# Five seams of an early-fusion block reordered: identity, picture loads, text powers, first keys, landing waits; 14 shared tiles ahead of the routed ones instead of 15

**Profiler page.** One profiled execution on the slowest core, in us unless ns is written; L12 is line 12 of the kernel. 1 busy time (PEld: TensorE's weight loads), 2 busy tenths in 40 slices (PEclk: granted clock), 3 DMA queues, 4 the chain that ended last, 5 costly groups with the idle time before them and its releaser, 6 DMA issues.

```text
span 1764.5 us, 44546 instructions
## 1 busy us (share of the span) xinstructions
PE 1634.9 (93%) x16177; PEld 1354.1 (77%) x16241; DVE 1343.1 (76%) x2669; ACT 827.6 (47%) x1628; POOL 700.8 (40%) x624
## 2 busy tenths in 40 slices
PE   3589997999999999789999999999999999999997
PEld 2457765666667777478888888999999999998886
DVE  2589997999999899689998877555555555555776
ACT  2245554555555455355644655444444444444332
POOL 2386774666667767442215770000000000000576
PEclk9799998999999999789999999999999999999998
DMA  8411020110100000033444763111111111111465
GB/s 218 109 63 46 22 69 21 45 45 22 40 22 20 21 20 20 21 123 108 161 139 152 252 229 127 62 48 48 48 50 51 48 48 48 48 48 48 144 203 177
DMA packets 101206, 142.55 MB, mean 81 GB/s; under 512 B 9720, under 2 KB 87880, under 8 KB 100680
## 3 DMA queue, kind: packets, MB, share of 16 engines
q1 hardware_dynamic: 92632, 119.06, 21.3%
q0 software_dynamic: 7872, 21.51, 3.7%
q10 hardware_dynamic: 592, 0.44, 0.1%
HBM read 87.62 MB, written 53.36 MB: 80 GB/s over the span
## 4 chain that ended last, share of the span: by engine, by line
PE 43%; DVE 9%; issue 2%; DMA 2%; POOL 1%; ACT 0%; POOLq 0%; DVEq 0%; SPq 0%
PE f_y L1446 7%; PE f_y L1447 7%; PE f_ps L1434 7%; PE f_y L1448 7%; PE f_ps L1435 7%; PE f_ps L1436 7%; DVE f_hl L1621 2%; DVE f_hh L1619 1%; PE f_t L1395 1%; DVE top_r L1064 1%; DVE wr L1710 1%; POOL f_arena L1943 1%; DMA f_arena<-y_rows,slot 1%; DMA out_dram<-f_arena 1%; DVE f_arena L1670 1%
## 5 line engine op out<-in xcount | busy, mean ns | idle before, releaser
L771 POOL TENSOR_TENSOR wr<-wr,head_of 128x1312 f16<-128x1312 f16 x130 | 305.5, 2369 | 125.0 <-DVE wr L838 118.3
L1529 ACT ACTIVATE f_hf<-f_ps,b1T_r,scale_r 128x256 f32<-128x256 f32 x384 | 195.7, 560 | 303.8 <-PE f_ps L1436 303.8
L1943 POOL DMA_INDIRECT f_arena<-y_rows,slot x82 | 86.1, 1050 | 607.9 <-DMA y_rows<-f_out 577.6
L1529 ACT ACTIVATE f_hf<-f_ps,b1T_s,scale_s 128x256 f32<-128x256 f32 (+1 forms) x336 | 168.9, 555 | 216.6 <-PE f_ps L1436 142.0
L1434 PE MATMUL f_ps<-f_xh,wr 128*128 128x256 f16 x768 | 209.4, 273 | 0.2 <-issue 0.2
L1448 PE MATMUL f_y<-wr,f_hl 128*128 x768 | 209.4, 273 | 0.0
L1435 PE MATMUL f_ps<-f_xl,wr 128*128 128x256 f16 x768 | 209.4, 273 | 0.0
L1446 PE MATMUL f_y<-wr,f_hh 128*128 x768 | 209.4, 273 | 0.0
L1447 PE MATMUL f_y<-wr,f_hh 128*128 x768 | 209.4, 273 | 0.0
L1436 PE MATMUL f_ps<-f_xh,wr 128*128 128x256 f16 x768 | 209.4, 273 | 0.0
L1446 PE MATMUL f_y<-w2s,f_hh 128*128 128x256 f16 x656 | 180.9, 276 | 8.4 <-DVE f_out L1651 6.2
(11 more groups left out here) (302 smaller groups left out, 3771.7 us busy)
## 6 DMA issues: line engine op xcount, KB each, us to landing
f_arena<-in_L_ffn_W_r_dram SPq DMA_DIRECT2D x64, 512.0 KB, 5.1
slot_rows<-wr SPq DMA_DIRECT2D x16, 784.0 KB, 3.6
f_rows<-slot_rows SPq DMA_DIRECT2D x48, 256.0 KB, 2.7
y_rows<-f_out SPq DMA_DIRECT2D x48, 256.0 KB
wr<-in_L_ffn_W_s_dram SPq DMA_DIRECT2D x16, 512.0 KB, 4.4
wr<-in_txt_dram SPq DMA_DIRECT2D x2, 2048.0 KB, 13.9
part_rows<-f_out SPq DMA_DIRECT2D x15, 256.0 KB
f_arena<-part_rows SPq DMA_DIRECT2D x15, 256.0 KB, 4.2
```

The source lines that it names most:

```text
L771: last = g.tensor_tensor(kbd[q][:, part], qk[q][:, 1, part].unsqueeze(1).to_broadcast([P, HG, SEQ]), head_of[:].unsqueeze(2).to_broadcast( ...
L1529: last = act.activation(hf[p % 2][:, j2, 0:cols], pair[p][:, j2, 0:cols], ACT.Gelu, bias=bias_of(2 * p + j2), scale=scale[:, 1:2])
```

**Timings so far.**

| what | us |
|---|---|
| median of 3 runs (1763.71 to 1768.22) | 1767.38 |
| the profiled execution, its time | 1766.29 |
| its span | 1764.5 |
| TensorE busy with matmuls | 1634.9 (93%) |
| VectorE / ScalarE / GpSimd busy | 1343.1 / 827.6 / 700.8 |
| mean granted TensorE clock | 0.976 of full |
| TensorE's wait for the front's end (normed rows of batch 0) | 15.1, once |
| TensorE's waits for GpSimd's spread keys | 12.8 in 3, the longest 8.2 |
| TensorE busy from 1740 us to the end of the span (24.5 us) | 11.38 |

**Reference program.**

```python
def reference(x, txt, ...):            # x (32, 3, 96, 96), txt (32, 128, 256), f32
    patches = conv_general_dilated_patches(x, (16, 16), (16, 16), 'VALID')   # 36 patches of 768 a picture
    h = concat([einsum('bnf,fh->bnh', patches, L0_tok_W), txt], axis=1)      # 32 x 164 x 256
    n = layernorm(h)
    q, k, v = n @ Wq.T + bq, n @ Wk.T + bk, n @ Wv.T + bv                    # 16 heads of 16
    h = h + softmax(causal(q @ k.T / 4)) @ v @ Wo.T + bo                     # per head, joined before Wo
    u = layernorm(h)
    xs = rmsnorm(u) * g;   expert(x) = gelu(x @ W1 + b1) @ W2 + b2           # 256 -> 1024 -> 256
    shared = sum of 2 shared experts on every token
    scores = sigmoid(u @ centroids)                                          # 8 routed experts
    routed = sum over the top 2 of (score / sum of scores) * expert
    return h + u + shared + routed
```

**Patch.** It does six things. (1) The block that makes the identity is dropped, and the identity is made by GpSimd inside the front, beside the first loads. (2) The picture comes in six transfers of one band of patches each, not three of two, and the last band is reordered by VectorE (ten lines of sixteen) and ScalarE (six) together. (3) VectorE takes the first patch stage earlier, and the text's powers are raised in two parts (rows 0 to 15, then the rest) between and behind those of the patches; the stores of the patch rows are shared out between the two queues in another way. (4) In attention's first step the high half of the spread keys is made by GpSimd, ahead of the normed rows of batch 1, and the low half by VectorE; the zeros are written a step later. (5) At the end of attention the normed rows of the first two pairs are made before the last residual, and the wait for the landing of the stored rows stands in the next block's queue. (6) 14 shared groups come first and 7 last: the eight experts are split in six tiles, one, two, two, one, one, one.

```diff
...
+FIRST_PAIRS = (0, 1)
+XN_AT = EXPERTS * 4 * HID - TT * D
+def pair_blocks(k):
+    return range(2 * k, min(2 * k + 2, TT))
+def normed_pair(dve, V, xn, k):
+    for t in pair_blocks(k):
+        last = dve.tensor_scalar(xn[:, t, :], V.h2[:, t, :], V.mean[:, t:t + 1], V.ar[:, t:t + 1], ALU.subtract, ALU.mult)
+    return last
...
-        plane_in = [sem(f"plane_in{y}") for y in range(GRID // 2)]
+        plane_in = [sem(f"plane_in{y}") for y in range(GRID)]
...
+        WHOLE, BY_DVE = slice(0, PATCH), 2 * PATCH // 3
+        PARTS_V = [(y, WHOLE) for y in (0, 2, 3, 4)] + [(GRID - 1, slice(0, BY_DVE))]
+        PARTS_A = [(1, WHOLE), (GRID - 1, slice(BY_DVE, PATCH))]
...
-                for n in range(GRID // 2):
-                    own = slice(2 * n * BAND, 2 * (n + 1) * BAND)
-                    sp.dma_start(planes[:, own], x_v[:, own]).then_inc(plane_in[n], 16)
+                for y in range(GRID):
+                    own = slice(y * BAND, (y + 1) * BAND)
+                    sp.dma_start(planes[:, own], x_v[:, own]).then_inc(plane_in[y], 16)
...
-                for stage in (0, 2):
+                for stage, own in enumerate((PLACED[0], PLACED[1][0::2], PLACED[2][0::2])):
                     sp.wait_ge(S["patch_placed"], stage + 1)
-                    for n, a, z in PLACED[stage]:
+                    for n, a, z in own:
                         sp.dma_start(by_line[n, a - n * PLANES:z - n * PLANES, :], h_rows[a % P:a % P + z - a, a // P, :]).then_inc(h_stored, 16)
...
+                g.memset(T["ident"][:], 0.0).then_inc(S["ident_done"], 1)
+                g.wait_ge(S["ident_done"], 1)
+                g.affine_select(out=T["ident"][:], in_=T["ident"][:], compare_op=ALU.not_equal, fill=1.0,
+                                base=0, pattern=[[-1, P]], channel_multiplier=1).then_inc(S["ident_done"], 1)
...
-                for stage, (first, last) in enumerate(STAGES):
-                    c = slice(first, last)
+                def root_patches(stage):
+                    c = slice(*STAGES[stage])
                     g.wait_ge(S["patch_done"], stage + 1)
                     g.tensor_tensor(h_rows[:, c, D + 1], p_rstd[:, c], expo[:, c], ALU.pow).then_inc(S["patch_placed"], 1)
-                g.wait_ge(S["eps_done"], 1)
-                g.tensor_tensor(rstd[:], rstd[:], expo[:], ALU.pow).then_inc(S["root_done"], 1)
+                def root_texts(n, first, last):
+                    c = slice(first, last)
+                    g.wait_ge(S["eps_done"], n)
+                    g.tensor_tensor(rstd[:, c], rstd[:, c], expo[:, c], ALU.pow).then_inc(S["root_done"], 1)
+                root_patches(0)
+                root_texts(1, 0, IN_PIECE)
+                root_patches(1)
+                root_patches(2)
+                root_texts(2, IN_PIECE, NB)
...
-                for n, y in enumerate(range(0, GRID, 2)):
-                    dve.wait_ge(plane_in[n], 16)
-                    dve.tensor_copy(dst[:, y], src[:, y]).then_inc(S["reordered_v"], 1)
+                for y, lines in PARTS_V:
+                    dve.wait_ge(plane_in[y], 16)
+                    dve.tensor_copy(dst[:, y, lines], src[:, y, lines]).then_inc(S["reordered_v"], 1)
                 copies(0, 4)
...
+                n_text = [0]
+                def text_moments(first, last):
+                    c = slice(first, last)
+                    dve.wait_ge(S["bn_done"], n_stats[0])
+                    moments_of(dve, stats[:, c], mean[:, c], rstd[:, c], gap[:, c], S["text_links"], n_text[0])
+                    n_text[0] += 3
+                    dve.tensor_scalar(rstd[:, c], rstd[:, c], 1.0 / D, LN_EPS, ALU.mult, ALU.add).then_inc(S["eps_done"], 1)
...
                 copies(8, 9)
-                texts(7, IN_PIECE)
+                place(0)
                 copies(9, 10)
-                texts(IN_PIECE, IN_PIECE + 2)
+                texts(7, 9)
                 copies(10, 11)
-                place(0)
+                texts(9, IN_PIECE)
+                text_moments(0, IN_PIECE)
                 copies(11, LINES)
-                texts(IN_PIECE + 2, IN_PIECE + 6)
+                texts(IN_PIECE, IN_PIECE + 7)
                 place(1)
+                texts(IN_PIECE + 7, IN_PIECE + 10)
                 place(2)
-                texts(IN_PIECE + 6, BATCH)
-                dve.wait_ge(S["bn_done"], n_stats[0])
-                moments_of(dve, stats[:], mean[:], rstd[:], gap[:], S["links"], 3 * len(STAGES))
-                dve.tensor_scalar(rstd[:], rstd[:], 1.0 / D, LN_EPS, ALU.mult, ALU.add).then_inc(S["eps_done"], 1)
+                texts(IN_PIECE + 10, BATCH)
+                text_moments(IN_PIECE, NB)
...
-                for n, y in enumerate(range(1, GRID, 2)):
-                    act.wait_ge(plane_in[n], 16)
-                    act.activation(dst[:, y], src[:, y], ACT.Copy).then_inc(S["reordered_a"], 1)
+                for y, lines in PARTS_A:
+                    act.wait_ge(plane_in[y], 16)
+                    act.activation(dst[:, y, lines], src[:, y, lines], ACT.Copy).then_inc(S["reordered_a"], 1)
                 copies(0, LINES)
...
-                act.wait_ge(S["patch_placed"], 2)
                 by_line = T["patch_h"].rearrange("(p n) d -> n p d", n=LINES)
-                for n, a, z in PLACED[1]:
-                    act.dma_start(by_line[n, a - n * PLANES:z - n * PLANES, :], h_rows[a % P:a % P + z - a, a // P, :]).then_inc(h_stored, 16)
+                for stage, own in ((1, PLACED[1][1::2]), (2, PLACED[2][1::2])):
+                    act.wait_ge(S["patch_placed"], stage + 1)
+                    for n, a, z in own:
+                        act.dma_start(by_line[n, a - n * PLANES:z - n * PLANES, :], h_rows[a % P:a % P + z - a, a // P, :]).then_inc(h_stored, 16)
...
+                pe.wait_ge(S["ident_done"], 2)
...
-                pe.wait_ge(S["reordered_v"], GRID // 2)
-                pe.wait_ge(S["reordered_a"], GRID // 2)
+                pe.wait_ge(S["reordered_v"], len(PARTS_V))
+                pe.wait_ge(S["reordered_a"], len(PARTS_A))
...
+        def blocks_of(eng, q, part):
+            return eng.tensor_tensor(kbd[q][:, part], qk[q][:, 1, part].unsqueeze(1).to_broadcast([P, HG, SEQ]),
+                                     head_of[:].unsqueeze(2).to_broadcast([P, HG, SEQ]), ALU.mult)
...
-                    pe.wait_ge(S["kbd_ready"], s + 1)
+                    if isinstance(s, int) and s == 0:
+                        pe.wait_ge(S["first_kbd"], 2)
+                    else:
+                        pe.wait_ge(S["kbd_ready"], s)
...
-                        last = g.tensor_tensor(kbd[q][:, part], qk[q][:, 1, part].unsqueeze(1).to_broadcast([P, HG, SEQ]),
-                                               head_of[:].unsqueeze(2).to_broadcast([P, HG, SEQ]), ALU.mult)
+                        last = blocks_of(g, q, part)
...
+                    if isinstance(s, int) and s == 1:
+                        g.memset(V.minus_half, -0.5)
+                        g.memset(zeros[:], 0.0).then_inc(S["zeros_ready"], 1)
...
+                g.wait_ge(S["qk_hi"], 1)
+                blocks_of(g, 0, HI).then_inc(S["first_kbd"], 1)
                 g.wait_ge(S["xt_done"], 1)
                 normed(1)
-                blocks(0, 0)
-                g.memset(V.minus_half, -0.5)
-                g.memset(zeros[:], 0.0).then_inc(S["zeros_ready"], 1)
...
+                    if not live and u == 2:
+                        dve.wait_ge(S["root_done"], 2)
+                        norm_factors(dve, V, GROUP_A, link)
+                        for k in FIRST_PAIRS:
+                            normed_pair(dve, V, T["xn_held"], k).then_inc(T["xn_made"], 1)
...
-                        dve.wait_ge(S["root_done"], 2)
-                        norm_factors(dve, V, GROUP_A, link)
                         statistics(BATCH - 1)
                 x_low(0, 0)
                 qk_low(0, 0)
+                dve.wait_ge(S["qk_lo"], 1)
+                blocks_of(dve, 0, LO).then_inc(S["first_kbd"], 1)
...
-                for par in range(2):
-                    sp.wait_ge(h2_stored[par], 16 * (BATCH // 2))
...
-EARLY = 15
+EARLY = 14
...
-    TWICE = SPLIT + 1
-    assert EARLY == 2 * EXPERTS - 1 and NT % 2 == 0
+    SPLITS = {SPLIT: (0,), SPLIT + 1: (1, 2), SPLIT + 2: (3, 4), SPLIT + 3: (5,), SPLIT + 4: (6,), SPLIT + 5: (7,)}
+    assert list(SPLITS) == list(range(SPLIT, EARLY)) and NT % 2 == 0
     LAST_BLOCKS = TT - BLK * (GROUPS - 1)
-    ITEMS = [EARLY, 0, 1, EARLY + 1, 2, 3, 4, EARLY + 2, 5, 6, EARLY + 3, 7, 8, 9, EARLY + 4, 10, 11, 12, EARLY + 5, 13, 14]
+    ITEMS = [EARLY, 0, 1, EARLY + 1, 2, 3, 4, EARLY + 2, 5, 6, EARLY + 3, 7, 8, 9, EARLY + 4, 10, 11, EARLY + 5, 12, 13, EARLY + 6]
...
-    assert sorted(ITEMS) == list(range(GROUPS)) and LATE == 6
+    assert sorted(ITEMS) == list(range(GROUPS)) and LATE == 7
...
+                for par in range(2):
+                    sp.wait_ge(T["h2_stored"][par], 16 * (BATCH // 2))
...
```

(90 more changed lines are left out.)

**Predicted.** TensorE was taken to bound the kernel (1634.9 of 1764.5 us busy), so only its idle time counts. The terms 9 + 3 + 2 + 2.5 + 10 - 2 sum to 24.5 us saved, so 1743 us, range 1736 to 1755.

**After the run.** New time over old: 0.9863, so faster.

The changed kernel took 1741.88 us (median of 4 runs, 1740.49 to 1744.63) against 1767.8 us before (4 runs, 1763.71 to 1769.64): the medians differ by 25.9 us. The ratio of the runs is put at 0.9863, with a 95% interval of 0.9851 to 0.9875, which is 22 to 26 us less. The forecast was 1743 us.

The account below looks back on a forecast made before the run.

Parts of the forecast that it names:

- The start: Before the first turn: without the identity's block the first load leaves near 1 us, first turn near 20.5 us; 9 us saved.
- the tail: Kernel's end, paced by GpSimd's gathers: a seventh late tile starts them one tile earlier, TensorE sets the end; about 10 us.
- way to a loss: Loads still start near 9 us, tiles 9 to 13 and late scatter outweigh the tail; about 1775 us, slower 0.02.
- the crowded tiles: Tiles 9 to 13: two experts split in tile 10 too, last expert's split waits for the last scatter; 2 us charged.
- The front's end: End of the front: last power halved, 18 columns left of 34, fewer text rows after the last patches; 3 us saved.
- The first keys: Attention's first step: TensorE starts first scores when second keys are projected, some 2.5 us earlier, 2 counted.
- Attention's end: Turn at 751.26 us no longer waits 4.73 us for rows, and the landing wait leaves the seam; 2.5 us saved.

**Why the prediction was right.**

The forecast was 24.5 us less, the medians show 25.9 and the two profiled spans 21.6. That the sum came so near is partly luck: two errors cancelled. The start gave about 4 us less than forecast, the tail about 3 us more. The forecast's way to a loss did not come true: it had feared that the loads still start near 9 us (they start at 0.81 us) and that the crowded tiles cost more than the tail returns (they cost 2.8 us of 12.9); its figure of 1775 us for that case had no working.

- **The main cause is the tail: the seventh late tile.** The forecast said that GpSimd's gathers pace the end and that one more late tile would let TensorE set it, for 10 us. With fifteen tiles first again and all else kept, the kernel took 1755.36 us, 13.5 us more than the changed kernel's 1741.88, and TensorE's single wait of 5.9 us behind a late result came back (6.2 us before, none after). With half of the gathers left out and as many adds, that kernel fell to 1745.97 us. So about 9 of the 13.5 us are the gathers' rate; the other 4 go with the last adds, which with six late tiles stand ahead of the last result in VectorE's queue. In the two profiles the stretch behind the last product shrank from 21.5 to 8.6 us. Its 12.9 us are 6.2 of wait, some 2.7 of slow matmuls behind the wait (0.42 us each at a granted clock of 0.50, which the forecast did not count), and 3.9 between TensorE's last matmul and the end (7.2 us before, 3.3 after). The order in which the groups are gathered changed with the cut, and no run separates the two.
- **The price of the crowded tiles** was forecast at 2 us and came out at 2.8: TensorE waits 2.36 us before the first routed matmul, because the last expert's halves are made only when the last scatter has landed (ScalarE idle 6.34 us until 1058.93 us). From ScalarE's start behind that landing to the first routed matmul it is 12.56 or 12.57 us in all four profiles with fourteen tiles first, while the start itself moves by ten microseconds, so the landing sets it. The reason was seen, but the slack that was to hide the wait was hardly there: in the kernel before TensorE had been idle for only 0.21 us at this place, and its first routed matmul came 1.13 us behind the last halves, as it does now (1.12). The last scatter also came later than the forecast took it to: 316.1 us behind the experts' first turn, before 311.1; what delays it no run isolated. Against the run with fifteen tiles the stretch from the experts' first turn to the first routed matmul, less one tile, is 2.5 us longer.
- **The start is the mis-sized term:** forecast 9 us, measured 5.2. The forecast put VectorE's five pieces behind the biases' turn and counted nothing that slows them; before, such a piece took some 1.5 us. In the changed kernel the first took 6.46 us and all five 12.32, since GpSimd's constants, earlier done by then, now run beside them. With GpSimd held back the five took 6.71 us and the first turn came at 19.38 us, near the forecast's 20.5. Three more profiles with the same front have the five pieces at 12.32 to 12.35 us and the first turn at 25.30 to 26.04 us, so the start gave 4.0 to 5.2 us. The Trainium skill, SBUF — State Buffer, section "Who interferes with whom", says that VectorE in its two-port modes and GpSimd share a pair of ports, and that whoever issues first gets it for the whole instruction while the other fully blocks. The trace agrees in kind: GpSimd's memsets kept their 1.06 and 0.55 us, while the copy beside them lasted 6.46 us. It does not agree in length: the copy began at 12.43 us, while a memset ran until 12.52 us, but it did not end behind that one; it ended at 18.89 us, behind the whole run of memsets (the last one ended at 17.62 us). Which mode the copies ran in no trace here shows.
- **Moving the identity is thus worth little.** With the identity ahead of the loads again the kernel took 1743.21 us, 1.3 us more, within the spread, and the first turn came 0.8 to 2.0 us later than in the four profiles with the new front, although the loads left 8.0 us later. Inside the front the identity itself got later too: GpSimd stood idle 10.24 us before it instead of 7.82, and VectorE, which begins with the biases that TensorE turns by the identity, began at 12.20 us, although ScalarE's first band was there by 8.51 us. Of the 5.2 us at the start, the other 3.2 come from the rest of the new front (the last band shared out: 1.03 us on VectorE beside 1.23 on ScalarE, where ScalarE alone took 2.91) and from a start that varies by a microsecond.
- **The front's end** was forecast at 3 us and gave 3.7: the last power is 3.23 us over 18 columns instead of 5.83 over 34.
- **The first keys** were forecast at 2 us. With the old order put back the second turn of normed rows comes 1.7 us later, so the size was about right. Against the kernel before only 1.0 shows in the profiles: there the granted clock was at full from about 96 us on, just before the second turn, while in the run with the old order it was 0.50 until 89 us, just behind it.
- **Attention's end** was forecast at 2.5 us and gave 2.3: the turn no longer waits for rows (4.73 us), but for the blocks' meeting (2.47 us).
- **Not foreseen and not settled:** between the second turn of normed rows and the last residual the changed kernel loses 1.3 of 650 us. No run isolated it. From the second turn to the experts' first turn the six profiles of the changed kernel and its variants take 652.3 to 653.9 us against 654.4 before, although the new end of attention should save 2.3, so something of the loss (0.1 to 1.8 us) is in all of them; the kernel before was profiled only once. No run put back the shared band, the front's end or attention's end alone; their worth rests on the two timelines.

**What to carry to other kernels.**

When an engine's queue of small gathers paces the end, move independent work from the front of the program behind the point where the gathers can start: work of one tile (21.4 us) moved there returned 13 us at a price of under 3. A wait of TensorE can cost more than its length, so look at the matmuls behind it too: 6.2 us of wait had 2.7 us of slow matmuls behind it. A load that starts earlier is worth only what the next engine can take; look at what else will run beside that engine once it is moved. VectorE copies and GpSimd memsets that work on the same on-chip memory at the same time can cost more than the overlap saves: here five copies took 12.32 us instead of 6.71.

**What was not expected of the hardware.**

- One VectorE copy of 96x1536 f32 took 6.46 us beside a run of GpSimd memsets and 1.49 us without them; GpSimd's mask (128x512 bf16), started while such copies were running, took 1.65 us instead of 0.65.
- Before GpSimd's first mask of the program (the identity's) GpSimd stood idle for 7.09 and 7.82 us in the two kernels with nothing beside it, and for 10.13 to 11.49 us in the five where the first loads were issued at the same time.
- TensorE's matmuls of 128x256 took 0.42 us instead of 0.27 for some 5 us behind waits of 6.19, 5.88 and 3.58 us (granted clock 0.50 to 0.55), and stayed at 0.27 us behind waits of 2.36, 1.26 and 1.10 us.
